# Experts' end: the last pair's activations cast and split in two halves, with the low part shared by GpSimd and VectorE

## The chip, the cores and the metric

One Trainium2 chip; the kernel runs on 8 of its cores, each of which computes one sequence of the batch of 8 (512 tokens of 128 features) by itself. The metric is the device time in microseconds of the slowest core. A core has five engines: TensorE (PE, with its weight loads as PEld), VectorE (DVE), ScalarE (ACT), GpSimd (POOL) and SyncE (SP, which issues DMAs). Each engine works through its own stream in order; semaphores hold one back until another has come to a point.

## The reference, cut to what matters

Four residual blocks: a local attention with latent tokens, an MLP with ternary weights, a rotary attention, and a mixture of experts. Each adds a layer norm of its result to x. The change is in the last one:

```python
gu = jnp.einsum('th,efh->etf', x, gate_up_w)          # 8 experts, F = 512
gate, up = (gu[..., :F], gu[..., F:])
hact = up * jax.nn.gelu(gate, approximate=False)
expert_out = jnp.einsum('etf,ehf->eth', hact, down_w)
out = jnp.einsum('eth,te->th', expert_out, combine)   # combine: weights of the two best experts
...
x = x + _layernorm(out)
```

All experts are computed for all tokens, and `combine` is zero for those not chosen.

## The kernel before, in words

TensorE multiplies in bf16. To keep precision, an f32 operand is split into a high part (its bf16 rounding) and a low part (f32 value less high part, rounded to bf16); a product is then three matmuls: high by high, high by low, low by high.

The experts' stage (the last 75 us) works on two groups of 256 tokens, one after the other, 8 experts each, 4 chunks of 128 hidden features per expert. That makes `HALVES` = 64 steps k. Two steps make a pair m = k // 2 (`NE * FC` = 32 pairs, 0 to 31), and two pairs one expert of one token group, ce (0 to 15). Per step:

- TensorE, `up(k)`: six matmuls, gate and up of one chunk into PSUM bank k % 4. It waits until `product(k - 4)` has freed the bank.
- ScalarE (L778): gelu of the gate part, PSUM to SBUF (`gact`).
- VectorE, `product(k)` (L1887): gelu times up, into one half (256 columns) of the f32 buffer `h1f[m % 4]`; it counts `h1_ready` up.

Per pair:

- ScalarE, `high_h1(n)` (L772): casts the 512 columns of pair n to bf16, the high part; counts `h1_hi` up. It waits for both products of the pair and for `down(n - 4)`, which frees the buffer. In ScalarE's stream `high_h1((k - 3) // 2)` stands behind the gelu of each odd step k, so pair 29 behind `gelu(61)`, pair 30 behind `gelu(63)`, and pair 31 behind the loop.
- GpSimd, the loop at L496 to L504, called `low(m)` below: subtracts the high part from the f32 value (L503, 512 columns), and counts `h1_lo` up.
- TensorE, `down(m)`: twelve matmuls of 128 columns, six on each half (f = 0, 1) of the pair. It waits for `h1_lo`, m + 1. TensorE's order written out by hand is `up(k)`, then `down((k - 7) / 2)` for odd k, so `down(28)` follows `up(63)`, and `down(29)`, `down(30)` and `down(31)` come one after the other behind it.

Per expert and token group, VectorE's `combine(ce)` (L1900, two instructions) waits for both `down` calls and adds the weighted PSUM result to `em`. In VectorE's stream `combine(ce)` stands behind `product(4 * ce + 11)`: `combine(13)` behind `product(63)`, `combine(14)` and `combine(15)` behind the loop. After `combine(15)` come the layer norm's statistics (L1701 to L1709), the inverse root on GpSimd (L378), the last rows (L1912) and their DMAs to the output (L361). The stage's matmuls are recorded under the helper's line L796; `down` calls are the rows `ps<-down_b,region`, `up` calls the rows `ps<-xh,gu_b`.

Of the kernel before, what the change touches and what calls it, by code (L numbers as in the profile page):

```python
# [15 lines left out]
ALU = mybir.AluOpType  # L16
# [13 lines left out]
NE, FE = 8, 512  # L30
FC = FF // P
# [34 lines left out]
HALVES = 2 * NE * FC  # L66
# [18 lines left out]
def build(nc, ins, out):  # L85
    ctx = ExitStack()
    with ctx:  # L87
# [121 lines left out]
        h1f = hT1.rearrange("p (r s) -> p r s", r=4)  # L209
        h1 = region[:, 2048:4096].bitcast(BF16).rearrange("p (r k s) -> p r k s", r=4, k=2)  # L210
# [11 lines left out]
        def rows_of(i):  # L222
# [27 lines left out]
            pj b_copied b_sq b_t1 b_tk b_t2 b_red b_ln b_rinv b_z b_zn b_tr b_hi b_lo  # L250
            v1_hi v1_lo v1_ones sr1 mx1_done nm_ps nm_ready sc1 e1 lo1 pv1
            ao_done aoT_ps aoT_ready out_ps y_taken root_ln
            em_ready xmT_ps xh_hi xh_lo lg_ps lg_max lg_exp gu_ps gelu_done h1_ready h1_hi h1_lo dn_ps dn_read
            final_ready stored""".split()
        sems = {n: sem(n) for n in names}
        (ones_set, warm_set, sel_set, minus_set, var_ready, root_first, root_pool, root_act, masks_set, abs_sums, gam_ps, thr_set, quantized, csq_set, split,
# [5 lines left out]
         pj, b_copied, b_sq, b_t1, b_tk, b_t2, b_red, b_ln, b_rinv, b_z, b_zn, b_tr, b_hi, b_lo,  # L262
         v1_hi, v1_lo, v1_ones, sr1, mx1_done, nm_ps, nm_ready, sc1, e1, lo1, pv1,
         ao_done, aoT_ps, aoT_ready, out_ps, y_taken, root_ln,
         em_ready, xmT_ps, xh_hi, xh_lo, lg_ps, lg_max, lg_exp, gu_ps, gelu_done, h1_ready, h1_hi, h1_lo, dn_ps,
         dn_read, final_ready, stored) = (sems[n] for n in names)

        def masked_keys(h):

            g, hh = divmod(h, G0)  # L270
            return km[:, h, :], ks[:, g, :], hmask[:, hh:hh + 1]
# [28 lines left out]
        def half(c):  # L300
            return slice(HT * c, HT * c + HT)
# [64 lines left out]
        def _(pool):  # L366
            def split_chunk(k):
                kind, _, hi, lo = staged_chunk(k)
                pool.wait_ge(slot_loaded[k % 2], 16 * (k // 2 + 1))
                pool.wait_ge(high_loaded[kind], 16)  # L370
                if k == QKV_CHUNKS + DOWN_CHUNKS:
                    pool.wait_ge(b_tr, 2 * ROUNDS)
                pool.tensor_tensor(lo, slots[k % 2], hi, ALU.subtract).then_inc(split, 1)

            def inverse_root(n, t=slice(0, T)):

                pool.wait_ge(var_ready, n + 1)
                pool.tensor_tensor(rstd[:, t], ve[:, t], mhalf[:, t], ALU.pow).then_inc(root_pool, 1)  # L378
# [118 lines left out]
            for m in range(NE * FC):  # L497
                if m in B_ROOT_AT:
                    inverse_root(B_ROOT_AT[m], half(1))
                if m == A_ROOT_AT:  # L500
                    inverse_root(9, half(0))
                pool.wait_ge(h1_hi, m + 1)
                pool.tensor_tensor(h1[:, m % 4, 1, :], h1f[:, m % 4, :], h1[:, m % 4, 0, :], ALU.subtract)\  # L503
                    .then_inc(h1_lo, 1)  # L504
            inverse_root(10, half(1))

# [2 lines left out]
        def _(act):  # L509
# [74 lines left out]
            for h in range(H):  # L584
# [3 lines left out]
                if h in LPT_AT:  # L588
                    k = LPT_AT.index(h)
# [108 lines left out]
            def take_chunk(k):  # L698
                act.wait_ge(aoT_ps, k + 1)
                if k >= 3:  # L700
                    act.wait_ge(out_ps, k - 2)
                act.copy(aoT[k % 3], bank(6)).then_inc(aoT_ready, 1)
# [12 lines left out]
            def take_rows(c):  # L715
                act.wait_ge(xmT_ps, c + 1)
                if c:
                    act.wait_ge(lg_ps, c)
                act.copy(xmT, ps[:, 6, 0:HS])
                act.copy(xh[:, 0, HS * c:HS * c + HS], ps[:, 6, 0:HS]).then_inc(xh_hi, 1)  # L720
# [47 lines left out]
            def high_h1(n):  # L768
                act.wait_ge(h1_ready, 2 * n + 2)
                if n >= 4:  # L770
                    act.wait_ge(dn_ps, n - 3)
                act.copy(h1[:, n % 4, 0, :], h1f[:, n % 4, :]).then_inc(h1_hi, 1)  # L772

            for k in range(HALVES):
                act.wait_ge(gu_ps, k + 1)
                if k >= RING:
                    act.wait_ge(h1_ready, k - RING + 1)
                act.activation(gact[:, k % RING, :], ps[:, k % RING, 0:256], ACT.Gelu).then_inc(gelu_done, 1)  # L778
                if k >= 3 and k % 2:
                    high_h1((k - 3) // 2)  # L780
                if k == B_AT["turn"]:
                    take_chunk(7)
                if k == B_AT["rows"]:
                    take_rows(1)
                if k == B_EXP_AT:
                    act.preload_act_table_set("natural_log_exp_and_others")  # L786
                    act.wait_ge(lg_max, 2)
                    act.activation(pr[:, half(1), :], pr[:, half(1), :], ACT.Exp).then_inc(lg_exp, 1)
                    act.preload_act_table_set("gelu_and_others")
            high_h1(NE * FC - 1)  # L790


        @block.tensor
        def _(pe):
            def mm(o, l, r, start=True, stop=True):
                return pe.matmul(o, l, r, start=start, stop=stop, skip_group_check=True)  # L796
# [536 lines left out]
            def down(m):  # L1333
                ce, second = divmod(m, 2)
                e = ce % NE
                pe.wait_ge(h1_lo, m + 1)
                if second == 0 and ce >= 2:
                    pe.wait_ge(dn_read, ce - 1)
                for f in range(2):
                    w = slice((FC * e + 2 * second + f) * P, (FC * e + 2 * second + f + 1) * P)  # L1340
                    for t in range(HT):
                        tile = slice(256 * f + t * P, 256 * f + (t + 1) * P)
                        o = ps[:, 4 + ce % 2, t * P:(t + 1) * P]
                        mm(o, h1[:, m % 4, 0, tile], down_b[:, 0, w], start=second == 0 and f == 0 and t == 0, stop=False)
                        mm(o, h1[:, m % 4, 0, tile], down_b[:, 1, w], start=False, stop=False)
                        last = mm(o, h1[:, m % 4, 1, tile], down_b[:, 0, w], start=False, stop=second == 1 and f == 1)
                last.then_inc(dn_ps, 1)

            for k in range(HALVES + LAG + 1):
                if k < HALVES:  # L1350
                    up(k)
                if k >= LAG and (k - LAG) % 2 == 0 and (k - LAG) // 2 < NE * FC:
                    down((k - LAG) // 2)
                if k == B_AT["turn"]:
                    turn_chunks(2 * QUADS - 1)
                if k == B_AT["out"]:
                    output(2 * QUADS - 1)
                if k == B_AT["rows"]:
                    turn_em(1)
                if k == B_AT["logits"]:  # L1360
                    logits(1)
# [3 lines left out]
        def _(dve):  # L1365
# [129 lines left out]
            for hh in range(G0):  # L1495
                dst, src, m = masked_keys(hh)
# [320 lines left out]
            def compare(t):  # L1817
                other = pr[:, t, :].unsqueeze(1).to_broadcast([P, NE, NE])
                mine = pr[:, t, :].unsqueeze(2).to_broadcast([P, NE, NE])
                dve.tensor_tensor(cmp1[:, t], other, mine, ALU.is_gt)  # L1820
                step(dve.tensor_tensor(cmp2[:, t], other, mine, ALU.is_equal))
# [68 lines left out]
            def combine(ce):  # L1890
                c, e = divmod(ce, NE)
                dve.wait_ge(dn_ps, 2 * (ce + 1))
                if e:
                    dve.wait_ge(dn_read, ce)
                for t in range(HT):
                    n, o = HT * c + t, ps[:, 4 + ce % 2, t * P:(t + 1) * P]
                    if e == 0:
                        last = dve.tensor_scalar(em[:, n, :], o, comb[:, n, e:e + 1], None, ALU.mult)  # L1898
                    else:
                        last = dve.scalar_tensor_tensor(out=em[:, n, :], in0=o, scalar=comb[:, n, e:e + 1],  # L1900
                                                        in1=em[:, n, :], op0=ALU.mult, op1=ALU.add)
                last.then_inc(dn_read, 1)
# [8 lines left out]
            def last_row(t):  # L1911
                dve.scalar_tensor_tensor(out=em[:, t, :], in0=em[:, t, :], scalar=rstd[:, t:t + 1], in1=x[:, t, :],  # L1912
                                         op0=ALU.mult, op1=ALU.add).then_inc(final_ready, 1)
# [7 lines left out]
            scale(0, pr)  # L1921
            compare(0)
            compare(1)
            combine_at = {4 * ce + 11: ce for ce in range(2 * NE - 1)}
            for k in range(HALVES):
                product(k)
                router_beside(k)
# [28 lines left out]
                    last_row(0)  # L1956
                if k == A_END_AT["rows"][1]:
                    last_row(1)
            for k in range(HALVES, max(combine_at) + 1):
                if k in combine_at:  # L1960
                    combine(combine_at[k])
            combine(2 * NE - 1)
            dve.wait_ge(dn_read, 2 * NE)
            stats_for_pool(1, em_rows(1))
# [96 lines left out]
```

## Time and profile before

| what | value |
|---|---|
| time, median of 3 runs | 290.06 us (289.67 to 290.14) |
| the profiled execution's own time | 290.33 us |
| its span, slowest of 8 cores (all: 285.7 to 288.5) | 288.5 us |
| busy share of the span: PE, PEld, DVE, ACT, POOL | 85%, 63%, 75%, 61%, 55% |
| `down` matmuls on TensorE | x384, 26.5 us busy |
| L503, the low parts on GpSimd | x32, 37.2 us, 1166 ns each |
| L772, the casts on ScalarE | x32, 19.7 us, 616 ns each |

How to read it: busy time is the sum of an engine's instructions, the share is of the slowest core's span, an average over stages with different limits. An instruction's row has its start in us from the span's start and its length; neighbouring equal instructions are merged (x2, x12), and what stands in brackets is how long the engine sat idle before it and who ended that. An instruction can start a little before its predecessor's end, since the engines overlap one's end with the next one's start. Matmul ends are modelled.

### The profile page before, as it was taken

What the parts mean: (1) busy time and instruction counts of PE and PEld (TensorE: products, weight loads), DVE (VectorE), ACT (ScalarE), POOL (GpSimd) and SP (SyncE); (2) the same over time, 40 slices, a digit from 0 to 9 for tenths busy, and PEclk for the clock granted to TensorE, in tenths of its full rate; (3) what the DMA queues carried; (4) which work ended last, traced back from release to release, by engine and by line L of the source; (5) the groups of instructions that cost most, each with busy time, mean ns of one, the idle gap of its engine ahead of it and who ended that gap; (6) DMA issues with size and microseconds to landing.
All of it is one profiled execution on the core that took longest, in us unless ns stands there. A gap on an engine that the chain in (4) does not pass through costs nothing. (4 is left out here: it accounts for less than half of the span.)

```text
span 288.5 us, 7244 instructions; the slowest of 8 cores (285.7 to 288.5 us)
## 1 busy us (share of the span) xinstructions
PE 245.6 (85%) x2834; PEld 180.7 (63%) x2834; DVE 217.7 (75%) x567; ACT 176.8 (61%) x334; POOL 159.3 (55%) x146
## 2 busy tenths in 40 slices
PE   7798767999987777789978878988999999999982
PEld 2345545675434444567747557766898787999981
DVE  5596697538568699999998998665957964768653
ACT  2568924463331574999968776756646578666660
POOL 3244458940000295789999395776505565567562
PEclk9999995999999999999999999999999999999998
DMA  6999844044000000000000005666100000000000
GB/s 156 219 172 167 242 130 144 3 73 75 1 0 2 0 0 3 0 3 3 2 0 2 2 0 151 178 180 160 69 3 2 2 0 3 3 0 13 11 0 18
DMA packets 7489, 15.84 MB, mean 55 GB/s; under 512 B 2048, under 2 KB 4256, under 8 KB 7200
## 3 DMA queue, kind: packets, MB, share of 16 engines
q1 hardware_dynamic: 6320, 10.95, 13.4%
q0 software_dynamic: 432, 3.93, 8.3%
q10 hardware_dynamic: 704, 0.50, 0.8%
q8 instruction: 22, 0.36, 0.5%
q14 instruction: 11, 0.09, 0.1%
HBM read 19.05 MB, written 0.26 MB: 67 GB/s over the span
## 5 line engine op out<-in xcount | busy, mean ns | idle before, releaser
L796 PE MATMUL ps<-region 64*128 64x256 bf16 (+7 forms) x524 | 52.4, 266 | 11.5 <-DVE mxw L1678 6.4
L503 POOL TENSOR_TENSOR region<-stage,region 128x512 bf16<-128x512 f32 x32 | 37.2, 1166 | 36.2 <-ACT region L772 36.0
L796 PE MATMUL ps<-xh,gu_b 128*128 128x256 bf16 x384 | 48.1, 273 | 0.8 <-DVE stage L1887 0.6
L796 PE MATMUL ps<-masks_b,ident_b 128*128 128x128 bf16 (+2 forms) x261 | 43.5, 286 | 5.7 <-DVE mv L1382 2.7
L796 PEld LDWEIGHTS ps<-region 64*128 64x128 bf16 (+3 forms) x524 | 28.9, 98 | 25.5 <-DVE mxw L1678 9.0
L1887 DVE TENSOR_TENSOR stage<-region,ps 128x256 f32<-128x256 f32 x64 | 26.4, 418 | 19.4 <-ACT region L778 18.6
L796 PEld LDWEIGHTS ps<-xh,gu_b 128*128 128x128 bf16 x384 | 36.0, 98 | 5.9 <-DVE stage L1887 2.4
L796 PEld LDWEIGHTS ps<-masks_b,ident_b 128*128 128x128 bf16 x261 | 19.9, 99 | 25.9 <-issue 12.3
L778 ACT ACTIVATE region<-ps 128x256 f32<-128x256 f32 x64 | 24.3, 386 | 16.6 <-PE ps L796 16.3
L1678 DVE TENSOR_REDUCE mxw<-ps 128x2 bf16<-128x512 f32 (+3 forms) x32 | 25.7, 824 | 4.4 <-PE ps L796 4.1
L796 PE MATMUL ps<-down_b,region 128*128 128x128 bf16 x384 | 26.5, 219 | 1.6 <-POOL region L503 1.6
L456 POOL TENSOR_TENSOR stage<-gu_b,csq 128x256 f32<-128x256 f32 x16 | 12.0, 751 | 27.8 <-ACT gu_b L650 27.7
L796 PEld LDWEIGHTS ps<-down_b,region 128*128 128x128 bf16 x384 | 23.8, 98 | 2.9 <-POOL region L503 2.2
L772 ACT CAST region<-stage 128x512 bf16<-128x512 f32 x32 | 19.7, 616 | 5.3 <-DVE stage L1887 5.1
L695 ACT ACTIVATE region<-ps 128x768 bf16<-128x768 f32 (+1 forms) x18 | 15.9, 884 | 10.3 <-PE ps L796 10.2
L796 PE MATMUL ps<-wqkv_b,xh 128*128 128x256 bf16 x144 | 19.4, 273 | 3.0 <-DVE gu_b L1632 1.7
L1459 DVE CUSTOM_DVE_ANT_0 ps<-ps,masks_b 128x256 f32<-128x256 f32 x48 | 19.0, 456 | 3.4 <-PE ps L796 3.4
L1685 DVE TENSOR_TENSOR region<-ps,region 128x768 bf16<-128x768 f32 (+1 forms) x18 | 18.7, 1039 | 3.5 <-ACT ps L696 3.4
L696 ACT ACTIVATE ps<-ps 128x768 f32<-128x768 f32 (+1 forms) x24 | 21.3, 886 | 0.0
L477 POOL TENSOR_TENSOR gu_b<-gu_b,rinv 128x512 f32<-128x512 f32 x16 | 16.7, 1041 | 8.0 <-issue 5.4
L796 PEld LDWEIGHTS ps<-wqkv_b,xh 128*128 128x128 bf16 x144 | 12.7, 98 | 6.6 <-DVE gu_b L1632 2.7
L394 POOL TENSOR_SCALAR region<-region,c_small 128x512 bf16<-128x512 bf16 x6 | 9.3, 1564 | 12.8 <-ACT region L543 12.8
(225 smaller groups left out, 517.1 us busy)
## 6 DMA issues: line engine op xcount, KB each, us to landing
gu_b<-in_gu POOLq DMA_DIRECT2D x1, 2048.0 KB, 23.2
first_w<-in_gu SPq DMA_DIRECT2D x4, 512.0 KB, 3.8
stage<-in_gu SPq DMA_DIRECT2D x4, 512.0 KB, 3.7
stage<-in_wqkv SPq DMA_DIRECT2D x2, 512.0 KB, 13.5
first_w<-in_down SPq DMA_DIRECT2D x2, 512.0 KB, 4.0
stage<-in_down SPq DMA_DIRECT2D x2, 512.0 KB, 4.5
down_b<-in_down POOLq DMA_DIRECT2D x1, 1024.0 KB, 9.8
wqkv_b<-in_wqkv POOLq DMA_DIRECT2D x1, 768.0 KB, 10.4
```

What stands on the lines that cost most here:

```text
L456: pool.tensor_tensor(dst[:, :, :, 0:mid], src[:, :, :, mid:HD1], sines(0, mid), ALU.mult)
L477: pool.tensor_tensor(zn[p % 2][a].rearrange("p (k d) -> p k d", d=HD1), rot1[a].rearrange("p (k d) -> p k d", d=HD1), rinv[:, a, :].unsque ...
L503: pool.tensor_tensor(h1[:, m % 4, 1, :], h1f[:, m % 4, :], h1[:, m % 4, 0, :], ALU.subtract)\
L695: act.activation(dst, src, ACT.Exp, scale=SCALE1).then_inc(e1, 1)
L696: act.activation(src, src, ACT.Exp, scale=SCALE1).then_inc(e1, 1)
L772: act.copy(h1[:, n % 4, 0, :], h1f[:, n % 4, :]).then_inc(h1_hi, 1)
L778: act.activation(gact[:, k % RING, :], ps[:, k % RING, 0:256], ACT.Gelu).then_inc(gelu_done, 1)
L796: return pe.matmul(o, l, r, start=start, stop=stop, skip_group_check=True)
L1459: last = dve.tensor_tensor_reduce(scores, scores, mask_rows, 1.0, NEG, ALU.add, ALU.max, mxb[:, g, qb, 2 * half + hh:2 * half + hh + 1])
L1678: last = dve.tensor_reduce(dst[:, :, 0:1], ps[:, 4:6, col:col + (qb + 1) * P], X, ALU.max)
L1685: dve.tensor_tensor(q[:, 1], ps[:, slot1(i):slot1(i) + 2, 0:w], q[:, 0], ALU.subtract).then_inc(lo1, 1)
L1887: dve.tensor_tensor(h1f[:, n % 4, 256 * part:256 * part + 256], gact[:, k % RING, :], ps[:, k % RING, 256:512], ALU.mult).then_inc(h1_read ...
```

## The change

ScalarE casts pair 30 right behind pair 29, ahead of `gelu(62)`. Pair 31 is cast as two halves of 256 columns, each as soon as its own product is there. GpSimd subtracts only half 0 of pair 31; VectorE subtracts half 1, behind its wait for the second cast (the count of `h1_hi` is then 33). TensorE's `down(31)` waits, ahead of its second half, for a new semaphore `h1_last`. On VectorE `combine(13)` moves from behind `product(63)` to behind `product(61)`, and `combine(14)` stands behind VectorE's subtraction.

```diff
 # GpSimd
                 pool.wait_ge(h1_hi, m + 1)
-                pool.tensor_tensor(h1[:, m % 4, 1, :], h1f[:, m % 4, :], h1[:, m % 4, 0, :], ALU.subtract)\
+                part = slice(0, 512 if m < NE * FC - 1 else 256)
+                pool.tensor_tensor(h1[:, m % 4, 1, part], h1f[:, m % 4, part], h1[:, m % 4, 0, part], ALU.subtract)\
                     .then_inc(h1_lo, 1)
 # ScalarE
-                if k >= 3 and k % 2:
+                if k >= 3 and k % 2 and k < HALVES - 1:
                     high_h1((k - 3) // 2)
+                if k == HALVES - 3:
+                    high_h1(NE * FC - 2)
...
-            high_h1(NE * FC - 1)
+            act.wait_ge(dn_ps, NE * FC - 4)
+            for f in range(2):
+                part = slice(256 * f, 256 * f + 256)
+                act.wait_ge(h1_ready, HALVES - 1 + f)
+                act.copy(h1[:, 3, 0, part], h1f[:, 3, part]).then_inc(h1_hi, 1)
 # TensorE, down(m)
                 for f in range(2):
+                    if f and m == NE * FC - 1:
+                        pe.wait_ge(h1_last, 1)
 # VectorE
-            combine_at = {4 * ce + 11: ce for ce in range(2 * NE - 1)}
+            combine_at = {4 * ce + 11: ce for ce in range(2 * NE - 3)}
...
-            for k in range(HALVES, max(combine_at) + 1):
-                if k in combine_at:
-                    combine(combine_at[k])
+                if k == HALVES - 3:
+                    combine(2 * NE - 3)
+            dve.wait_ge(h1_hi, NE * FC + 1)
+            dve.tensor_tensor(h1[:, 3, 1, 256:512], h1f[:, 3, 256:512], h1[:, 3, 0, 256:512], ALU.subtract)\
+                .then_inc(h1_last, 1)
+            combine(2 * NE - 2)
             combine(2 * NE - 1)
```

## Rows read from the trace of the kernel before

**Rows 1.** Spans and granted clock of the cores: the slowest core.
```profile
core 7: 288.5 us, clock 0.984
```

**Rows 2.** Waits from 274 us on: waiting line, releaser, us in total, times, longest.
```profile
DVE norm L1900 <- PE ps L796: 2.1, 1, 2.1
PEld ps L796 <- POOL region L503: 1.5, 2, 1.0
```

**Rows 3.** Timeline of TensorE from 274.5 us on: start, length, what, count [idle before].
```profile
276.75 0.83 PE L796 MATMUL ps<-down_b,region 128*128 128x128 bf16 x12
277.42 1.47 PE L796 MATMUL ps<-xh,gu_b 128*128 128x256 bf16 x12
278.73 1.50 PE L796 MATMUL ps<-down_b,region 128*128 128x128 bf16 x24
281.11 0.84 PE L796 MATMUL ps<-down_b,region 128*128 128x128 bf16 x12 [0.88 <-POOL region L503]
282.22 0.84 PE L796 MATMUL ps<-down_b,region 128*128 128x128 bf16 x12 [0.27 <-POOL region L503]
```

**Rows 4.** Timeline of GpSimd over the same stretch.
```profile
277.92 1.16 POOL L503 TENSOR_TENSOR region<-stage,region 128x512 bf16<-128x512 f32 x1 [0.82 <-ACT region L772]
279.90 2.27 POOL L503 TENSOR_TENSOR region<-stage,region 128x512 bf16<-128x512 f32 x2 [0.82 <-ACT region L772]
```

**Rows 5.** Timeline of ScalarE over the same stretch.
```profile
277.23 0.61 ACT L772 CAST region<-stage 128x512 bf16<-128x512 f32 x1
278.27 0.39 ACT L778 ACTIVATE region<-ps 128x256 f32<-128x256 f32 x1 [0.43 <-PE ps L796]
278.93 0.39 ACT L778 ACTIVATE region<-ps 128x256 f32<-128x256 f32 x1 [0.27 <-PE ps L796]
279.21 1.21 ACT L772 CAST region<-stage 128x512 bf16<-128x512 f32 x2
```

**Rows 6.** Timeline of VectorE over the same stretch.
```profile
277.37 0.42 DVE L1887 TENSOR_TENSOR stage<-region,ps 128x256 f32<-128x256 f32 x1 [0.16 <-ACT region L778]
278.76 0.42 DVE L1887 TENSOR_TENSOR stage<-region,ps 128x256 f32<-128x256 f32 x1 [0.97 <-ACT region L778]
279.35 0.42 DVE L1887 TENSOR_TENSOR stage<-region,ps 128x256 f32<-128x256 f32 x1 [0.16 <-ACT region L778]
279.68 1.32 DVE L1900 SCALAR_TENSOR_TENSOR norm<-ps,comb,norm 128x128 f32<-128x128 f32 x4
283.11 0.61 DVE L1900 SCALAR_TENSOR_TENSOR norm<-ps,comb,norm 128x128 f32<-128x128 f32 x2 [2.10 <-PE ps L796]
```

**Rows 7.** Timeline of TensorE's weight loads over the same stretch.
```profile
278.62 1.44 PEld L796 LDWEIGHTS ps<-down_b,region 128*128 128x128 bf16 x24
281.11 0.67 PEld L796 LDWEIGHTS ps<-down_b,region 128*128 128x128 bf16 x12 [1.05 <-POOL region L503]
```

**Rows 8.** Timeline of GpSimd on core 1.
```profile
277.14 2.27 POOL L503 TENSOR_TENSOR region<-stage,region 128x512 bf16<-128x512 f32 x2 [0.82 <-ACT region L772]
```

**Rows 9.** Groups by line and shape, whole span: count | busy, mean ns | idle.
```profile
L503 POOL TENSOR_TENSOR region<-stage,region 128x512 bf16<-128x512 f32 x32 | 37.2, 1166 | 36.2 <-ACT region L772 36.0
L373 POOL TENSOR_TENSOR gu_b<-stage,gu_b 128x1024 bf16<-128x1024 f32 x4 | 8.5, 2132 | 2.7 <-DMA stage<-in_gu 2.7
L1508 DVE TENSOR_TENSOR region<-region,lmx 128x1024 f32<-128x1024 f32 x1 | 3.1, 3094 | 0.0
L720 ACT CAST xh<-ps 128x256 bf16<-128x256 f32 x2 | 0.8, 378 | 0.0
```

**Rows 10.** Timeline of VectorE, 229 to 234 us.
```profile
229.37 1.40 DVE L1732 TENSOR_TENSOR x<-x,means 128x256 f32<-128x256 f32 x1
...
233.36 0.42 DVE L1738 TENSOR_TENSOR xh<-norm,xh 128x256 bf16<-128x256 f32 x1
```

**Rows 11.** Timeline of GpSimd, 229 to 234 us.
```profile
229.33 1.16 POOL L503 TENSOR_TENSOR region<-stage,region 128x512 bf16<-128x512 f32 x1 [1.14 <-ACT region L772]
...
233.44 1.35 POOL L503 TENSOR_TENSOR region<-stage,region 128x512 bf16<-128x512 f32 x1 [0.46 <-ACT region L772]
```

More of the change, by code:

```diff
@@ L252, in build @@
             ao_done aoT_ps aoT_ready out_ps y_taken root_ln
-            em_ready xmT_ps xh_hi xh_lo lg_ps lg_max lg_exp gu_ps gelu_done h1_ready h1_hi h1_lo dn_ps dn_read
+            em_ready xmT_ps xh_hi xh_lo lg_ps lg_max lg_exp gu_ps gelu_done h1_ready h1_hi h1_lo h1_last dn_ps dn_read
             final_ready stored""".split()
@@ L264, in build @@
          ao_done, aoT_ps, aoT_ready, out_ps, y_taken, root_ln,
-         em_ready, xmT_ps, xh_hi, xh_lo, lg_ps, lg_max, lg_exp, gu_ps, gelu_done, h1_ready, h1_hi, h1_lo, dn_ps,
+         em_ready, xmT_ps, xh_hi, xh_lo, lg_ps, lg_max, lg_exp, gu_ps, gelu_done, h1_ready, h1_hi, h1_lo, h1_last, dn_ps,
          dn_read, final_ready, stored) = (sems[n] for n in names)
```

## The prediction

> **What bounds the kernel now.** I read the page first: the profiled execution took 290.33 us, of which the slowest core's span is 288.5 us [rows 1], so 1.83 us lie around the span; the median of the runs shown is 290.06 us, 0.27 below this execution. Then came the list of waits over the last 15 us [rows 2]: TensorE and its weight loads wait only for GpSimd's L503, twice, and VectorE waits 2.1 us for TensorE. The reader is to see that the last thing that anybody waits for in the experts is GpSimd. The timelines of each engine over the same stretch then give the schedule. TensorE [rows 3] is without a gap until 280.23: the last two `up` calls start at 277.42, `down(28)` and `down(29)` are the x24 at 278.73, which ends at 280.23. Then `down(30)` waits until 281.11 and `down(31)` until 282.22, each 0.05 us behind a GpSimd instruction: GpSimd [rows 4] runs `low(29)` from 277.92, and `low(30)` and `low(31)` as the x2 from 279.90, which end at about 281.06 and at 282.17. GpSimd is back to back there, and before it it waited 0.82 us for ScalarE. ScalarE [rows 5] casts pair 29 at 277.23, then waits for TensorE for `gelu(62)` (278.27) and `gelu(63)` (278.93), and only then casts pairs 30 and 31 (279.21 and about 279.81). But pair 30's second product has been there since 277.37 + 0.42 = 277.79 [rows 6]. So the end is a relay: cast 30 late by the order of ScalarE's stream, GpSimd 1.11 us per pair against 0.67 us that TensorE needs for a `down` (weight loads: 0.67 for x12 [rows 7]), then `combine(15)` at 283.11 [rows 6] and a tail of 5.4 us to the span's end that the diff doesn't touch. The other cores show the same pattern at another time, core 1's pair of GpSimd instructions at 277.14 with the same 2.27 us and the same 0.82 us ahead [rows 8]. What is won here is won on whichever core is slowest.
>
> **Part 1, pair 30 cast sooner.** The cast moves from behind `gelu(63)` to behind cast 29. Cast 29 starts at 277.23 and a successor can start 0.60 later (the two casts of the x2 are 1.21 - 0.61 = 0.60 apart), at 277.83, and the product that it needs ends at 277.79. So it starts at 277.83 and ends at 278.44. Its other wait, `down(26)`, lies a whole period before `down(27)` of 276.75 [rows 3]. GpSimd's `low(29)` ends at 279.08, so `low(30)` starts at 279.03 and ends at 280.19, where it ended at 281.06: 0.87 us sooner. The price is on ScalarE: `gelu(62)` starts at 277.83 + 0.60 = 278.43 instead of 278.27, so `product(62)` comes at about 278.92 instead of 278.76 and ends at 279.34. It still stands ahead of `product(63)`, whose gelu starts at 278.93 when TensorE releases it and not before: ScalarE is free at 278.43 + 0.28 = 278.71 (a gelu is followed by the next instruction 0.28 us on [rows 5]). The cover is 0.22 us; were it gone, each ns would go into pair 31's second half.
>
> **Part 2, pair 31 in halves.** Half 0's cast waits for `product(62)`, 279.34, and starts at about 279.40. A cast of 256 columns took 378 ns [rows 9] (from PSUM, where this one reads SBUF); half of a whole cast's 0.61 [rows 5] and the whole of it are the bounds, I take 0.39, next to the row of its width. Half 1 waits for `product(63)`, which ends at 279.35 + 0.42 = 279.77; ScalarE is free at 279.68. It runs from 279.83 to 280.22, where the whole cast ended at 280.42. The added `down(28)` count is old by then.
> GpSimd's half: no row has this shape. L503 takes 1166 ns for 512 columns and the same kind of subtraction 2132 ns for 1024 [rows 9], a slope of 1.9 ns per column, which gives 0.68 us for 256. Bounds: not below 0.58 (half of 1166), not above 1.16. I take 0.67 to 0.68, as the two rows lie on a line. It starts behind `low(30)` at 280.14 and ends at 280.81.
> VectorE's half: released by cast 1 at 280.27. The nearest row is L1738, also bf16 from two SBUF tiles, 256 columns, 0.42 us undisturbed [rows 10]. But it runs beside GpSimd's half, and such pairs are in the trace. L1732, 256 columns from two SBUF tiles, was begun at 229.37 and took 1.40 us, to 230.77, beside a GpSimd L503 of 229.33 to 230.49 [rows 10, 11]: it came 0.28 us behind GpSimd's end. The other order shows too: L1738 at 233.36 to 233.78, and the L503 that began at 233.44 took 1.35 instead of 1.16. So the later one waits the earlier one out. Here GpSimd's half (280.14) begins 0.13 us ahead of VectorE's (280.27), so VectorE's ends at 280.81 + 0.28 = 281.09, not at 280.69. Both ends lie ahead of the 281.24 at which TensorE comes to that half (part 3), so the blocking is paid out of slack, and costs something only in the other order (rival A).
> The Trainium skill's page "SBUF — State Buffer", section "Who interferes with whom", has the rule for this: a VectorE instruction with two SBUF inputs contends with a GpSimd one that reads SBUF, and the second to issue blocks fully. By that rule the trace agrees (1.40 and 1.35 us). The rule speaks against sharing a subtraction between these two engines, and it makes the order of issue decide, which is rival A; on the sum of the forecast it has no effect.
>
> **Part 3, TensorE.** `down(29)`'s weight loads end at 278.62 + 1.44 = 280.06 [rows 7]. `down(30)` is released by `low(30)` at 280.19 + 0.05 = 280.24, and its loads run 0.67 to 280.91. `down(31)`'s first half needs GpSimd's half at 280.86: no wait. Its second half stands behind the new wait in `down` at 280.91 + 0.33 = 281.24, and VectorE's half is there at 281.14: no wait, 0.10 us to spare. Nothing is queued on TensorE behind that wait but the six last matmuls. Loads end at 281.58; the matmuls of a `down` end 0.17 behind its loads (0.84 against 0.67), at 281.75, and `combine(15)` starts 0.05 later, at 281.80.
>
> **Part 4, VectorE's order.** `combine(13)` moves ahead of `product(62)`: it starts at 277.37 + 0.33 = 277.70 (0.33 as from 279.35 to 279.68), `down(27)` (276.75 + 0.83 = 277.58) is done, it takes 0.60 and VectorE is free at 278.3, ahead of 278.92. `combine(14)` now stands behind the blocked share: 281.0 to 281.65, ahead of 281.80. Both are hidden, the second by only 0.15 us; behind it stands `combine(15)` alone.
>
> **Sum.** `combine(15)` from 283.11 to 281.80: 1.31 us off, the tail unchanged. Against its own time 290.33 - 1.31 = 289.02; on the median 290.06 - 1.31 = 288.75. Bound above the gain: TensorE entirely without a gap, `down(30)` and `down(31)` 0.67 each behind the x24 that ends at 280.23, matmuls end at 281.57, `combine(15)` at 281.62, gain 1.49, 288.57. Bound below: the rivals.
>
> **Rivals.** A: VectorE's half gets in first. Cover against it is the 0.13 us above. Then GpSimd's half comes behind 280.69 + 0.52 (the blocked L503 ended 1.01 us behind L1738's 233.78, 0.15 less than its plain time, and 0.67 - 0.15 = 0.52), at 281.21; `down(31)` starts at 281.26, its matmuls end at 282.10, `combine(15)` at 282.15. Gain 0.96, 289.1.
> B: GpSimd's half costs what a whole one does, 1.16: it ends at 281.30, VectorE's at 281.58, `down(31)` runs 281.35 to 281.68 and from 281.68 for its second half, `combine(15)` at 282.24. Gain 0.87, 289.2. Against it: the two rows on a line.
> C: the early cast brings nothing, since something else than the order holds it (the change does not do what it says). Only the halves work: `low(30)` ends at 281.06 as now, GpSimd's half at 281.68, `down(31)`'s loads run 281.78 to 282.45, `combine(15)` at 282.67. Gain 0.44, 289.6, within what can't be told from no change (0.2%, 0.58 us). Against it: the product at 277.79.
> D, the slower side: VectorE's share is held far longer than GpSimd's half lasts, and the last six matmuls stand behind it. It decides from a share of 2.24 us: 280.27 + 2.24 + 0.05 + 0.33 + 0.17 + 0.05 = 283.11. The longest row of a VectorE subtraction with two SBUF inputs is L1508, 3094 ns [rows 9], for 1024 columns. A share that long ends at 283.36, `combine(15)` starts at 283.96: 0.85 slower, 290.9. Against it: no GpSimd instruction is left that could hold it beyond 280.81, and L1732 went on right behind the one that held it.
>
> **How the numbers follow.** Forecast 0.76 (its own range 288.4 to 289.1, as the runs before spread over 0.5 us); A 0.07; B 0.05; C 0.04; D 0.03; no difference for a reason that I don't see 0.03; slower in the same way 0.02. The likeliest is 288.7 to 288.8. The range 288.3 to 289.4 takes in the bound of 288.57 with the runs' spread, A and B, and leaves out C and D. Faster 0.88, same 0.07, slower 0.05.
>
> **What would show it.** In the changed kernel: a cast at 277.8 ahead of `gelu(62)`, which slips by 0.16; GpSimd x2 from 277.92, with the whole `low(30)` ended at about 280.2; its half about 0.67 long; VectorE's share begun at about 280.27 and 0.8 long, not 0.42; TensorE with one gap under 0.2 us behind the x24, and none in `down(31)`; `combine(15)` at 281.8, and 5.4 us from it to the span's end as before. Wrong it would be with `product(63)` later than 279.35, a gap of TensorE in front of the last six matmuls, or `combine(15)` waiting for `combine(14)`.

## The result, and the profile after

The changed kernel takes 289.25 us (median of 22 runs, 287.94 to 290.03) where the kernel before takes 290.11 us (22 runs); the ratio is 0.9965, with a 95% interval of 0.9953 to 0.9977, or 0.67 to 1.36 us off, 1.0 in the middle (the medians differ by 0.86). The forecast was 1.31 us off, 288.75 us, with 288.3 to 289.4 as its range. Repeated beside runs of the kernel before on another chip, the ratio was 0.9950 (0.9931 to 0.9970). In some executions the cores of one die were granted less clock than the others and took longer (one run of v5 below: 0.91 against 0.99, and 298.89 us); such runs are left out of every comparison here.

The profiled execution took 289.39 us, its slowest core, core 2, 287.6 us. On that core `down(28)` starts at 279.12, where it was 278.73 in the rows of before; so 0.39 has to be taken off the times below to compare them. First the timelines of the last microseconds by engine, in the columns of the earlier ones (L503 is now L504, L796 L803, L772 L773, L778 L779, L1887 L1896, L1900 L1909; L797 are the halved casts, L1971 is VectorE's share; the experiments below shift these numbers by a few lines again):

```profile
277.81 1.47 PE L803 MATMUL ps<-xh,gu_b 128*128 128x256 bf16 x12
279.12 3.03 PE L803 MATMUL ps<-down_b,region 128*128 128x128 bf16 x48
...
279.01 1.44 PEld L803 LDWEIGHTS ps<-down_b,region 128*128 128x128 bf16 x24
280.64 1.34 PEld L803 LDWEIGHTS ps<-down_b,region 128*128 128x128 bf16 x24 [0.19 <-POOL region L504]
...
277.62 1.21 ACT L773 CAST region<-stage 128x512 bf16<-128x512 f32 x2
278.74 0.38 ACT L779 ACTIVATE region<-ps 128x256 f32<-128x256 f32 x1
279.32 0.38 ACT L779 ACTIVATE region<-ps 128x256 f32<-128x256 f32 x1 [0.21 <-PE ps L803]
279.73 0.87 ACT L797 CAST region<-stage 128x256 bf16<-128x256 f32 x2
...
278.10 0.60 DVE L1909 SCALAR_TENSOR_TENSOR norm<-ps,comb,norm 128x128 f32<-128x128 f32 x2
279.22 0.94 DVE L1896 TENSOR_TENSOR stage<-region,ps 128x256 f32<-128x256 f32 x2 [0.52 <-ACT region L779]
280.63 0.87 DVE L1971 TENSOR_TENSOR region<-stage,region 128x256 bf16<-128x256 f32 x1 [0.47 <-ACT region L797]
281.42 0.60 DVE L1909 SCALAR_TENSOR_TENSOR norm<-ps,comb,norm 128x128 f32<-128x128 f32 x2
282.19 0.61 DVE L1909 SCALAR_TENSOR_TENSOR norm<-ps,comb,norm 128x128 f32<-128x128 f32 x2 [0.18 <-PE ps L803]
...
278.31 2.90 POOL L504 TENSOR_TENSOR region<-stage,region 128x512 bf16<-128x512 f32 x3 [0.82 <-ACT region L773]
```

What [rows 3] showed in three pieces, x24, a gap of 0.88 and one of 0.27, is one x48 of 3.03 us. The weight loads show the one gap that is left, 0.19 us ahead of `down(30)`. ScalarE casts pairs 29 and 30 back to back (x2 at 277.62), where [rows 5] have cast 30 behind the last gelu; GpSimd's 0.82 us of waiting [rows 4] stands once and no longer between pairs 29 and 30. VectorE's share took 866 ns. `combine(15)` follows 3.07 us behind the start of `down(28)`, where [rows 3, 6] have 4.38; this distance is 3.07 or 3.08 on all eight cores, and 4.37 or 4.38 on all eight cores of before.

And of the list of waits from 274 us on, the lines that answer to [rows 2]:

```profile
PEld ps L803 <- POOL region L504: 0.2, 1, 0.2
DVE norm L1909 <- PE ps L803: 0.2, 1, 0.2
```

1.5 and 2.1 us of waiting have become 0.2 and 0.2.

### The profile page after: what moved, and what is told of

It reads as the page before. It is cut to its first block and busy times, and to the rows that moved or that the text cites. A ratio compares the mean times of both kernels' runs of the same rounds, so it can differ in the third digit from the quotient of the medians.

```text
span 287.6 us, 7241 instructions; the slowest of 8 cores (284.5 to 287.6 us)
## 1 busy us (share of the span) xinstructions
PE 245.1 (85%) x2829; PEld 180.8 (63%) x2834; DVE 219.1 (76%) x568; ACT 176.6 (61%) x335; POOL 158.7 (55%) x146
## 5 line engine op out<-in xcount | busy, mean ns | idle before, releaser
L803 PE MATMUL ps<-region 64*128 64x256 bf16 (+7 forms) x524 | 52.4, 266 | 11.5 <-DVE mxw L1687 6.4
L504 POOL TENSOR_TENSOR region<-stage,region 128x512 bf16<-128x512 f32 (+1 forms) x32 | 36.7, 1152 | 35.3 <-ACT region L773 35.3
L803 PE MATMUL ps<-xh,gu_b 128*128 128x256 bf16 x384 | 48.1, 273 | 0.8 <-DVE stage L1896 0.6
L803 PE MATMUL ps<-masks_b,ident_b 128*128 128x128 bf16 (+2 forms) x256 | 42.6, 284 | 6.2 <-DVE mv L1391 2.6
L803 PEld LDWEIGHTS ps<-region 64*128 64x128 bf16 (+3 forms) x524 | 28.9, 97 | 25.7 <-DVE mxw L1687 9.0
L1896 DVE TENSOR_TENSOR stage<-region,ps 128x256 f32<-128x256 f32 x64 | 26.4, 418 | 18.9 <-ACT region L779 18.0
L803 PEld LDWEIGHTS ps<-xh,gu_b 128*128 128x128 bf16 x384 | 36.0, 98 | 5.9 <-DVE stage L1896 2.4
L803 PEld LDWEIGHTS ps<-masks_b,ident_b 128*128 128x128 bf16 x261 | 19.9, 99 | 25.9 <-issue 12.3
L779 ACT ACTIVATE region<-ps 128x256 f32<-128x256 f32 x64 | 24.2, 384 | 16.2 <-PE ps L803 15.9
L803 PE MATMUL ps<-down_b,region 128*128 128x128 bf16 x384 | 26.4, 219 | 0.5 <-POOL region L504 0.5
L803 PEld LDWEIGHTS ps<-down_b,region 128*128 128x128 bf16 x384 | 23.8, 98 | 1.6 <-POOL region L504 0.9
L773 ACT CAST region<-stage 128x512 bf16<-128x512 f32 x31 | 19.0, 615 | 5.3 <-DVE stage L1896 5.2
L803 PE MATMUL ps<-wqkv_b,xh 128*128 128x256 bf16 x144 | 19.4, 273 | 3.0 <-DVE gu_b L1641 1.7
L803 PEld LDWEIGHTS ps<-wqkv_b,xh 128*128 128x128 bf16 x144 | 12.7, 98 | 6.6 <-DVE gu_b L1641 2.7
```

Of the source, the lines that this page charges most:

```text
L504: pool.tensor_tensor(h1[:, m % 4, 1, part], h1f[:, m % 4, part], h1[:, m % 4, 0, part], ALU.subtract)\
L1896: dve.tensor_tensor(h1f[:, n % 4, 256 * part:256 * part + 256], gact[:, k % RING, :], ps[:, k % RING, 256:512], ALU.mult).then_inc(h1_read ...
```

## The experiments

The measure that all of them share is the distance from the start of `down(28)` to the start of `combine(15)` (below: the distance). Whole times scatter more than most of the effects; so beside the ratio stands the mean span over all eight cores and all compared runs, against the same of the kernel before on the same chip, with a 95% interval from the scatter of the runs' means. The first four ran on one chip (before: 291.30 us), the other four on another (290.31 us).

Two theories were about the whole time. S: what differs between 1.31 us at the end and the measured change is chance, by which of eight cores is the slowest. R: the changed streams cost some 0.3 us somewhere ahead of the end. The expectations of the first four speak of the whole time, and there the interval of each ratio holds both theories; the mean span was named as a measure only from the repeat on.

**e1, the early cast alone** (from the changed kernel):

```diff
-                part = slice(0, 512 if m < NE * FC - 1 else 256)
+                part = slice(0, 512)
...
-            act.wait_ge(dn_ps, NE * FC - 4)
-            for f in range(2):
...
+            high_h1(NE * FC - 1)
...
-                    if f and m == NE * FC - 1:
-                        pe.wait_ge(h1_last, 1)
...
-            dve.wait_ge(h1_hi, NE * FC + 1)
-            dve.tensor_tensor(h1[:, 3, 1, 256:512], h1f[:, 3, 256:512], h1[:, 3, 0, 256:512], ALU.subtract)\
-                .then_inc(h1_last, 1)
```

> Pair 30 is cast sooner, pair 31 stays whole (one cast, one GpSimd subtraction, no share on VectorE). Theory (a relay: cast, GpSimd, TensorE): the cast of pair 31 runs from 279.82 to 280.43 in the times of the kernel before, GpSimd from 280.48 to 281.64, and combine(15) starts at 282.58. From the start of down(28) to combine(15) that is 3.85 us, where before has 4.38: 0.53 us faster, 289.5. Rival (GpSimd's rate alone set the end, so that an earlier start of one of its instructions gives the whole 0.87): 3.51, 0.87 faster. On the whole time: theory S (what the change gave beyond the experts' end is scatter of the earlier stages) expects the whole time to move by the same 0.53 within the interval; theory R (the changed streams cost some 0.3 us elsewhere) expects only 0.2.

Measured: the distance is 3.86 or 3.87 us, ratio 0.9983 (0.9955 to 1.0012), mean span 0.43 us less (0.23 to 0.63). The relay stands and the rival falls: GpSimd waited again, 0.31 us, for the whole cast of pair 31. The timeline of GpSimd on core 7:

```profile
278.45 2.27 POOL L504 TENSOR_TENSOR region<-stage,region 128x512 bf16<-128x512 f32 x2 [0.82 <-ACT region L773]
281.02 1.15 POOL L504 TENSOR_TENSOR region<-stage,region 128x512 bf16<-128x512 f32 x1 [0.31 <-ACT region L773]
```

So the early cast without the halves is worth 0.52 of the 1.31 us: it brings `low(30)` forward by 0.87, but pair 31 then waits for its cast.

**e2, the halves alone**:

```diff
-                if k >= 3 and k % 2 and k < HALVES - 1:
+                if k >= 3 and k % 2:
                     high_h1((k - 3) // 2)
-                if k == HALVES - 3:
-                    high_h1(NE * FC - 2)
```

> Pair 31 in halves with VectorE's share, but pair 30 is cast behind gelu(63) as before. GpSimd's low(30) then ends at 281.06 as before. VectorE's share is released at about 280.55, while low(30) still runs, and GpSimd's half only at 281.01. If whoever issued first gets the shared access to SBUF: VectorE's share runs right behind low(30), ends at 281.34, GpSimd's half is held back to 281.86, and combine(15) is 4.07 us behind the start of down(28), 0.31 us faster than before, 289.8. If GpSimd keeps it from one instruction to the next: half until 281.68, share to 281.96, distance 3.94, 0.44 faster, 289.6. On the whole time theory S expects the same as the distance, theory R about 0.3 less.

Measured: the distance is 4.07 or 4.08 us, ratio 0.9991 (0.9977 to 1.0006), mean span 0.20 us less (0.06 more to 0.46 less). That is the first of the two cases. My rival C had costed this arrangement at a gain of 0.44, with GpSimd going first; it is 0.31. The timeline of core 7, which begins with the merged whole and half of GpSimd:

```profile
279.12 1.96 POOL L504 TENSOR_TENSOR region<-stage,region 128x512 bf16<-128x512 f32 x2 [0.82 <-ACT region L773]
279.69 0.87 DVE L1969 TENSOR_TENSOR region<-stage,region 128x256 bf16<-128x256 f32 x1 [0.70 <-ACT region L795]
280.32 1.48 PEld L801 LDWEIGHTS ps<-down_b,region 128*128 128x128 bf16 x24 [1.04 <-POOL region L504]
```

VectorE's share began at 279.69, while GpSimd's whole one was running (279.12 and 1151 ns), and ended at 280.56, 0.29 behind it. GpSimd's half, which GpSimd had ready behind its whole one, took 851 ns instead of 668 and ended at 281.08, 0.52 behind VectorE. So here the instruction that waited for the other engine went ahead of that engine's next one, and the price put on rival A (0.52) is the price seen here. Halves and early cast bring 0.31 and 0.52 alone and 1.31 together, 0.48 us more than their sum. The rows of the two runs show what each lacks: in e2 TensorE still stands 0.87 us for `low(30)`, and in e1 GpSimd stands 0.31 us for the whole cast and then subtracts 512 columns.

**e3, both halves on GpSimd**:

```diff
+            pool.wait_ge(h1_hi, NE * FC + 1)
+            pool.tensor_tensor(h1[:, 3, 1, 256:512], h1f[:, 3, 256:512], h1[:, 3, 0, 256:512], ALU.subtract)\
+                .then_inc(h1_last, 1)
             inverse_root(10, half(1))
...
-            dve.wait_ge(h1_hi, NE * FC + 1)
-            dve.tensor_tensor(h1[:, 3, 1, 256:512], h1f[:, 3, 256:512], h1[:, 3, 0, 256:512], ALU.subtract)\
-                .then_inc(h1_last, 1)
```

> As the changed kernel, but GpSimd subtracts both halves of pair 31, VectorE none. Theory: half 0 from 280.14 to 280.81, half 1 to 281.44, the last six matmuls start at 281.49 and combine(15) at 282.04: 3.31 us behind the start of down(28), against 3.07 in the changed kernel, so the share on VectorE is worth 0.24 us, and this one is 1.07 us faster than before, 289.0. Rival (the blocking makes the share worth nothing): 3.07. Theory S: the whole time falls by about 1.07; theory R: by 0.7.

Measured: the distance is 3.32 to 3.35 us, ratio 0.9973 (0.9957 to 0.9988), mean span 0.78 us less (0.60 to 0.96). Sharing with VectorE is worth 0.25 us in spite of the blocking. The weight loads of core 7 show the stall in front of the last six matmuls:

```profile
279.53 1.01 PEld L806 LDWEIGHTS ps<-down_b,region 128*128 128x128 bf16 x18 [0.19 <-POOL region L504]
280.79 0.34 PEld L806 LDWEIGHTS ps<-down_b,region 128*128 128x128 bf16 x6 [0.25 <-POOL region L507]
```

**e4, both halves on VectorE**:

```diff
-            for m in range(NE * FC):
+            for m in range(NE * FC - 1):
                 pool.wait_ge(h1_hi, m + 1)
...
+            dve.wait_ge(h1_hi, NE * FC)
+            dve.tensor_tensor(h1[:, 3, 1, 0:256], h1f[:, 3, 0:256], h1[:, 3, 0, 0:256], ALU.subtract)\
+                .then_inc(h1_first, 1)
             dve.wait_ge(h1_hi, NE * FC + 1)
...
-                pe.wait_ge(h1_lo, m + 1)
+                if m < NE * FC - 1:
+                    pe.wait_ge(h1_lo, m + 1)
+                else:
+                    pe.wait_ge(h1_first, 1)
```

> As the changed kernel, but VectorE subtracts both halves of pair 31 and GpSimd stops with pair 30. VectorE's half 0 is released at 279.83 while GpSimd's low(30) runs until 280.19: by the blocking it ends 0.28 us behind that, at 280.47 (0.64 us long), and half 1, with GpSimd idle, takes 0.42 us and ends at about 280.84. TensorE needs them at 280.91 and 281.24, so combine(15) stays 3.07 us behind the start of down(28): 1.31 faster than before, the same as the changed kernel. Rival (the length of 0.87 us of VectorE's share has another cause than GpSimd's instruction beside it, such as its first run or the mixed types): half 1 again 0.87 us long, ends at 281.3, and combine(15) comes 0.1 later.

Measured: the distance is 3.07 or 3.08 us, ratio 0.9972 (0.9954 to 0.9990), mean span 1.21 us less (0.99 to 1.43). GpSimd isn't needed for pair 31 at all. The first half took 700 ns and the second, with GpSimd idle, about 410; the two are seen again in v3, whose VectorE timeline on core 0 is:

```profile
276.81 0.70 DVE L1976 TENSOR_TENSOR region<-stage,region 128x256 bf16<-128x256 f32 x1
277.43 0.41 DVE L1979 TENSOR_TENSOR region<-stage,region 128x256 bf16<-128x256 f32 x1
```

The same instruction in shape and types costs 0.87, 0.70 or 0.41 us according to what GpSimd does beside it, and beside GpSimd it ends 0.28 to 0.29 us behind GpSimd's subtraction each time, in v4 too, where it takes 0.84; so the length of the share in the changed kernel is waiting, and no first-run or type cost.

**The changed kernel once more** (no edit):

> The changed kernel once more, to see what of the 1.31 us at the experts' end reaches the whole time. Theory S (the slowest of eight cores is picked by chance in the earlier stages, and this scatter blurs the difference): the mean span over all eight cores, over all runs, falls by 1.31 against the kernel before, within about 0.2. Theory R (the changed streams cost about 0.3 us somewhere ahead of the experts' end): the mean span falls by 1.0 or less.

Measured: ratio 0.9950 (0.9931 to 0.9970), 288.89 us against 290.31; mean span 1.31 us less, but with only five runs to compare between 0.8 and 1.8, so that alone it doesn't tell S from R. e4, whose end is the same, gave 1.21 (0.99 to 1.43) with eleven, which holds R's 1.0 too.

**v3, tile by tile at the end** (from e4):

```diff
-                for f in range(2):
-                    for t in range(HT):
+                for f, t in ([(0, 0), (1, 0), (0, 1), (1, 1)] if m == NE * FC - 1 else [(0, 0), (0, 1), (1, 0), (1, 1)]):
...
+                        if (f, t) == (1, 0) and m == NE * FC - 1:
+                            last.then_inc(dn_tile, 1)
...
-            combine(2 * NE - 1)
...
+            for t in range(HT):
+                n, o = HT + t, ps[:, 7 if t else 5, t * P:(t + 1) * P]
+                if t:
+                    dve.wait_ge(dn_ps, 4 * NE)
+                else:
+                    dve.wait_ge(dn_tile, 1)
+                last = dve.scalar_tensor_tensor(out=em[:, n, :], in0=o, scalar=comb[:, n, NE - 1:NE],
+                                                in1=em[:, n, :], op0=ALU.mult, op1=ALU.add)
```

The second token tile of the last expert goes to PSUM bank 7.

> VectorE subtracts both halves of pair 31 as in e4, and down(31) goes by token tile (tile 0 over both halves first, tile 1 into another PSUM bank), so that combine(15) can take tile 0 while TensorE still works on tile 1. Theory: in the times of the kernel before, tile 0's combine at about 281.46 and tile 1's at 281.80, the end of both at 282.14 where the changed kernel has 282.41: 0.27 us less, 1.58 less than before in all. Rival (combine(14), now behind two subtractions, ends too late to let tile 0 in early): tile 0's combine at 281.75 or later, and nothing or 0.05 us gained.

Measured: from the start of `down(28)` to the first tile's combine 2.80 us (expected: 281.46 - 278.73 = 2.73), and to the first instruction of the statistics 3.45, where the changed kernel has 282.84 - 279.12 = 3.72 and the kernel before 5.02: 0.27 and 1.57 us less. Ratio 0.9945 (0.9931 to 0.9959), mean span 1.46 us less (1.20 to 1.72). `combine(14)`, behind two subtractions, ended at 278.37 on core 0, ahead of the tile's 278.57, so the rival falls.

**v4, TensorE without a gap** (from e4):

```diff
+                if m == NE * FC - 2:
+                    for f in range(2):
+                        part = slice(256 * f, 256 * f + 256)
+                        pool.tensor_tensor(h1[:, 2, 1, part], h1f[:, 2, part], h1[:, 2, 0, part], ALU.subtract)\
+                            .then_inc((h1_half, h1_lo)[f], 1)
+                    continue
...
+                if m == NE * FC - 2:
+                    pe.wait_ge(h1_half, 1)
...
+                    if f and m == NE * FC - 2:
+                        pe.wait_ge(h1_lo, m + 1)
```

> As e4, and GpSimd subtracts pair 30 in two halves, the first of which releases down(30). Theory: the one gap that TensorE has left (0.19 us ahead of down(30)) goes, the second half comes 0.15 us later than the whole did and still in time, VectorE's first share ends at 280.62 instead of 280.47, and combine(15) is 2.89 us behind the start of down(28): 1.49 less than before. Rival: the 0.15 us that two instructions cost GpSimd pass through VectorE's blocked share to down(31), and combine(15) stays at 3.0 or more.

Measured: ratio 0.9959 (0.9937 to 0.9981), mean span 1.49 us less (1.20 to 1.78). Weight loads and GpSimd on core 0:

```profile
276.53 2.78 PEld L809 LDWEIGHTS ps<-down_b,region 128*128 128x128 bf16 x48
...
276.94 1.30 POOL L506 TENSOR_TENSOR region<-stage,region 128x256 bf16<-128x256 f32 x2
```

The 48 weight loads run without a gap, 2.78 us where the changed kernel has 280.64 + 1.34 - 279.01 = 2.97. Here `combine(14)` and `combine(15)` run into each other (one x4), so I read the statistics' start: 3.52 us behind `down(28)`, 0.20 less than in the changed kernel and 1.50 less than before (expected: 1.49), so the rival falls.

**v5, v3 with the last inverse root on ScalarE**:

```diff
-            inverse_root(10, half(1))
...
+            act.preload_act_table_set("natural_log_exp_and_others")
+            act.wait_ge(var_ready, 11)
+            act.activation(ve[:, half(1)], mv[:, half(1), 1], ACT.Ln, bias=eps_ln[:, 0:1]).then_inc(root_ln, 1)
+            act.wait_ge(root_ln, 3)
+            act.activation(rstd[:, half(1)], ve[:, half(1)], ACT.Exp, scale=-0.5).then_inc(root_act, 1)
...
-            stats_for_pool(1, em_rows(1))
+            stats(1, em_rows(1)).then_inc(var_ready, 1)
...
-            dve.wait_ge(root_pool, 4)
+            dve.wait_ge(root_act, 7)
             last_row(HT)
```

> v3, and the last inverse root goes from GpSimd (0.80 us and two handovers) to ScalarE as a logarithm and an exponential, whose table is loaded behind the last cast while ScalarE is idle. Theory: from combine's last tile to the span's end 0.45 us less than in v3, since the logarithm takes 0.30 and the exponential 0.21 us in the rows of before; 2.0 us less than before in all. Rival (handovers eat it, or the table is loaded on the path after all): 0.2 us or less, or 0.8 us more.

Measured: 288.41 us against 290.31, ratio 0.9923 (0.9907 to 0.9940), mean span 2.08 us less (1.79 to 2.37). It is the fastest of all here. From the combine to the span's end it takes 4.85 to 4.94 us on the eight cores, where v3 takes 5.34 to 5.43: 0.5 us less. A part of it is not the engine's: `stats_for_pool` adds epsilon on VectorE (0.17 us in v3), and here that addition is the logarithm's bias. ScalarE on core 0, where the table load lies in idle time and the root waits for VectorE's statistics alone:

```profile
278.58 1.28 ACT L797 ACT_TABLE_LOAD   x1
281.35 0.30 ACT L799 ACTIVATE ve<-mv,eps_ln 128x2 f32<-128x2 f32 x1 [1.49 <-DVE mv L1722]
281.68 0.20 ACT L801 ACTIVATE rstd<-ve 128x2 f32<-128x2 f32 x1
```

**On S and R.** Everything from ScalarE's last table load ahead of the experts has a fixed length, and the cores differ before it. ScalarE's timeline at that load, before, on its cores 1 and 7:

```profile
210.42 1.28 ACT L766 ACT_TABLE_LOAD   x1
...
213.18 1.28 ACT L766 ACT_TABLE_LOAD   x1
```

and after, on its cores 7 and 2:

```profile
210.48 1.28 ACT L767 ACT_TABLE_LOAD   x1
...
213.57 1.28 ACT L767 ACT_TABLE_LOAD   x1
```

These are each kernel's earliest and latest core. The earliest two agree within 0.06 us, the latest differ by 0.39, and the mean over eight cores is 211.8 before and 211.6 after. From the load to the span's end the latest core takes 288.5 - 213.18 = 75.3 before and 287.6 - 213.57 = 74.0 after, 1.3 less. The profiled span fell by 0.9 only, because the latest core was 0.4 later.

The other cores and kernels settle most of it. From that load to the start of `down(28)` it is 65.54 to 65.57 us on every core of before, after and all eight runs, so nothing was lost between the load and `down(28)`, and the time from the load to the span's end shows the gain alone (mean over the cores: 75.3 us before, 74.0 after and in the repeat; e1 74.8, e2 75.0, e3 74.3, e4 74.0, v3 and v4 73.8, v5 73.3). Ahead of the load, where the change has no line, an effect of 0.3 us can't be told from the scatter. The mean spans alone are weaker: R's 1.0 for the changed end lies inside the repeat's interval and e4's. They do follow the ends (v3, v4, v5: 1.46, 1.49 and 2.08, where the ends give 1.57, 1.50 and 2.07), but for e3: 0.78 (0.60 to 0.96), where its end gives 1.05. As e3's own time from the load to the end is 1.07 shorter than before, what it lacks lies ahead of the load. What makes the cores differ by 3 us there wasn't tried.

## Why the prediction was right or wrong, point by point

**Part 1, the early cast.** The casts and GpSimd's chain were right; `gelu(62)` came 0.08 us sooner than forecast. In times of before (0.39 taken off), casts 29 and 30 begin at 277.23 as x2, `gelu(62)` at 278.35 (forecast 278.43), `gelu(63)` is unmoved at 278.93, and GpSimd's chain begins at 277.92. ScalarE's cover was larger than forecast: counted as the forecast did, it is 278.93 - (278.35 + 0.28) = 0.30 us against 0.22. The 0.21 us in brackets ahead of `gelu(63)` only look like the forecast's 0.22; they count from the gelu's end. None of this reached the sum, since `gelu(63)` waited for TensorE in both.

**Part 2, the halves.** GpSimd's half took 668 ns, on the line through [rows 9]; rival B falls with it. The halved cast took 405 ns (forecast 0.39), not the 378 of the row from PSUM. VectorE's share ran from 280.24 to 281.11 (forecast 280.27 to 281.09). The share began 0.09 us behind GpSimd's half and took 0.87 us, against 0.41 for e4's second half with GpSimd idle. The Trainium skill's page "SBUF — State Buffer", section "Who interferes with whom", states that a VectorE instruction with two SBUF inputs contends with a GpSimd instruction that reads SBUF, and that the issue order decides which of them blocks. By that rule the trace agrees. Rival A didn't come about here, but its order did in e2, with the price that it was given (GpSimd's half ended 0.52 us behind VectorE's).

**Part 3, TensorE.** The gap ahead of `down(30)` was 0.19 (forecast 280.24 - 280.06 = 0.18), and there was none in `down(31)`. That the last six matmuls had only 0.10 us to spare is not refuted, though the trace doesn't show spare time directly; e3, where that half comes later, shows their stall of 0.25.

**Part 4, VectorE's order.** `combine(13)` at 277.71, `combine(14)` from 281.03 to 281.63, ahead of `combine(15)` at 281.80, as forecast. v3 shows that it was not in the way.

**The sum.** `combine(15)` was to start at 281.80, 3.07 us behind `down(28)`, and did, on every core. Rival C, with 0.44 for the halves alone, was mis-sized (e2: 0.31), as it gave GpSimd the precedence that VectorE had. No run shows anything of rival D or of a reason unnamed.

**From the sum to the whole time.** This is where the forecast was off: 288.75 against 289.25. The time lies inside the range of 288.3 to 289.4, but outside the 288.4 to 289.1 given to the forecast itself, and nearest to rival B's 289.2; by the time alone one would have picked B or A, and only the rows show that neither came about. The step was to take 1.31 from the median of three runs and to put 0.5 us of scatter around it. The kernel before ran from 289.44 to 291.81 in 22 runs, the changed one from 287.94 to 290.03. The interval of the gain, 0.67 to 1.36 us, just includes 1.31, as does that of the repeat (0.9 to 2.0), so the size of the effect is not contradicted; the term that was mis-sized is the scatter of the slowest of eight cores, which in the profiled pair alone gave 0.4 us back.

## What to carry to other kernels

When the last items of a pipeline drain through several engines, look for an item that is ready but stands in one engine's stream behind something that it doesn't need, and cut the last item so that each engine works on a part; each by itself brought 0.52 and 0.31 us, both 1.31. Compute such an end from instruction durations and releases, and judge it by a distance within the trace that is equal on all cores (here to 0.01 us before and after), since the slowest core's whole time carries the scatter of everything before. A blocked instruction costs the end nothing while the one that waits for it has slack: know that slack before sharing work between VectorE and GpSimd.

## What the runs showed of the hardware

- A subtraction of two SBUF tiles on VectorE (256 columns, 0.41 us) that is begun beside a GpSimd subtraction ends 0.28 to 0.29 us behind it: it takes 0.87 us in the changed kernel and in e2, 0.84 in v4, 0.70 in e4.
- In e2 a VectorE instruction that was already waiting went ahead of GpSimd's next one, though GpSimd had it ready behind the one that was running: GpSimd's half took 851 ns instead of 668.
- GpSimd's subtraction cost 668, 1157 and 2132 ns for 256, 512 and 1024 columns: about 0.18 us and 1.9 ns per column.
